# Last stage rebuilt, and another passage to the routed experts

**Trace summary.** The page is one execution under the profiler, slowest core; times in us unless marked ns, Lnnn a source line. Parts: engine busy times, 40 slices in busy tenths (PEclk is TensorE's granted clock), DMA queues, the critical chain, the costliest instruction groups (busy, mean ns, idle before and its releaser), DMA issues. The chain is left out here.

```text
span 2195.1 us, 34827 instructions
## 1 busy us (share of the span) xinstructions
PE 1887.2 (86%) x9947; PEld 1197.3 (55%) x9948; DVE 1278.2 (58%) x3104; ACT 821.7 (37%) x1372; POOL 685.0 (31%) x770
## 2 busy tenths in 40 slices
PE   4799989999898999889999994999999859999850
PEld 0555544655434655435645432777777648888740
DVE  3356666356566356665466626555556746655578
ACT  1335555145453255453255532222222124555300
POOL 0101115001125011133011242544445679510364
PEclk8789999899999899999899996999999979999975
DMA  6312231222212222403122214222221478644577
GB/s 207 82 30 55 48 101 59 69 58 59 68 50 69 58 59 59 116 1 110 30 58 59 63 58 178 91 92 91 91 91 58 153 247 263 207 150 153 179 263 271
DMA packets 107274, 230.66 MB, mean 105 GB/s; under 512 B 23384, under 2 KB 23384, under 8 KB 107116
## 3 DMA queue, kind: packets, MB, share of 16 engines
q1 hardware_dynamic: 82160, 167.94, 25.7%
q0 software_dynamic: 14848, 50.34, 6.8%
q10 hardware_dynamic: 10112, 10.51, 1.6%
HBM read 112.28 MB, written 66.12 MB: 81 GB/s over the span
## 5 line engine op out<-in xcount | busy, mean ns | idle before, releaser
L401 ACT ACTIVATE pr<-sc 128x1024 f32<-128x1024 f32 (+3 forms) x384 | 308.1, 811 | 264.6 <-PE sc L670 244.5
L325 POOL TENSOR_SCALAR_AFFINE_SELECT pr<-pr 128x256 f32<-128x256 f32 x256 | 105.7, 413 | 952.9 <-ACT pr L401 952.7
L690 PE MATMUL O<-pr,V 128*32 128x512 f32 (+3 forms) x3072 | 328.3, 501 | 14.5 <-ACT oD L413 14.5
L514 DVE TENSOR_REDUCE mx<-ring 128x1 f32<-128x512 f32 x256 | 169.7, 679 | 240.6 <-PE ring L645 239.0
L510 DVE CUSTOM_DVE_ANT_0 ring<-ring,mask 128x512 f32<-128x512 f32 (+3 forms) x512 | 240.9, 512 | 66.8 <-PE ring L645 64.7
L670 PE MATMUL sc<-stk 128*128 128x512 f32 (+3 forms) x768 | 244.6, 400 | 15.2 <-ACT pr L401 13.1
L670 PEld LDWEIGHTS sc<-stk 128*128 128x128 f32 x768 | 116.9, 191 | 255.4 <-ACT pr L401 154.6
L645 PE MATMUL ring<-stk 96*128 96x512 f32 (+3 forms) x768 | 216.3, 381 | 10.2 <-DVE mx L510 4.3
L645 PEld LDWEIGHTS ring<-stk 96*128 96x128 f32 x768 | 144.1, 202 | 57.1 <-DVE mx L510 18.9
L636 PE MATMUL ring<-hhi,whi 128*128 128x512 f32 x256 | 112.4, 439 | 27.1 <-DVE hlo L489 15.2
L539 DVE RECIPROCAL oD<-oD 128x128 f32<-128x128 f32 x128 | 117.7, 935 | 28.4 <-ACT oD L413 28.4
(11 more groups left out here) (278 smaller groups left out, 3844.1 us busy)
## 6 DMA issues: line engine op xcount, KB each, us to landing
stk<-st SPq DMA_DIRECT2D x384, 128.0 KB, 2.4
x_e<-xs SPq DMA_DIRECT2D x79, 256.0 KB, 2.7
ys<-y_e SPq DMA_DIRECT2D x79, 256.0 KB, 2.1
xt<-in_L_attn_x_dram ACTq DMA_DIRECT2D x16, 512.0 KB, 6.4
st<-in_L_attn_x_dram SPq DMA_DIRECT2D x32, 256.0 KB, 2.7
x1d<-pr SPq DMA_DIRECT2D x32, 256.0 KB, 2.0
raw_e<-in_L_ffn_w_up_dram POOLq DMA_DIRECT2D x16, 512.0 KB, 5.1
raw_e<-in_L_ffn_w_down_dram POOLq DMA_DIRECT2D x16, 512.0 KB, 6.2
```

Source lines behind the costliest of these rows:

```text
L325: nc.gpsimd.affine_select(out=t, in_=t, compare_op=ALU.is_ge, fill=0.0, base=0, pattern=[[0, 2], [1, P]], channel_multiplier=-1).then_inc( ...
L401: nc.scalar.activation(pr[:, g % PRB, :, off:], sc[g % 2][:, :, off:], ACT.Exp, scale=SCALE).then_inc(exp_done, 1)
L514: nc.vector.tensor_reduce(mx[:, heads[0]:heads[-1] + 1, qt, part], bank[:, 0:len(heads) * w].rearrange("p (e k) -> p e k", e=len(heads)), ...
L690: last = nc.tensor.matmul(O[row:row + 32, off:], V[:, col:col + DH], pr[:, g % PRB, e, off:], start=(i == 0), stop=(i == 4 * c + 3))
```

**Timings so far.**

| what | value |
|---|---|
| time, median of 3 runs | 2197.07 us (2196.78 to 2199.55) |
| the profiled execution's own time | 2196.82 us |
| its span | 2195.1 us |
| PE busy | 1887.2 us (86%) |
| DVE busy | 1278.2 us (58%) |
| ACT busy | 821.7 us (37%) |
| POOL busy | 685.0 us (31%) |
| GpSimd's last addition of the shared stage starts | 1758.20 us |
| first instruction of the last stage in the chain of waits (PE) | 2059.87 us |
| first gather of the last stage is issued | 2062.15 us |

**Reference program.**

```python
h = _layernorm(x) * (1 + ca) + sa
x = x + ga * _L0_attn_ref(h, ...)
h = _layernorm(x) * (1 + cb) + sb
topk_indices, topk_weights = _router(h, router_weight, e_bias)     # 2 of 16 experts
routed = sum over the 2 experts of weight * (relu(h @ w_up[e]) ** 2 @ w_down[e])
shared = relu(h @ shared_up) ** 2 @ shared_down
return x + gb * (routed + shared)
```

**Change tried.**

- Row numbers: VectorE makes them for all 32 tiles at the end of the routed stage, into `slots`.
- Last stage: ScalarE makes the squares (`Square`) and the first weighted term of each tile outside the late chunk; VectorE makes the low parts and three operations per tile; GpSimd issues gathers only, tile by tile, up to eight tiles ahead. All gate rows are loaded once, base rows per tile. The late chunk moves from fourth to sixth place, and its down product has four PSUM banks in place of two.
- Passage to the routed stage: the first three loads of `xs` rows are issued by SyncE inside the shared stage, once all scatters have landed; GpSimd's splitting of the first expert's weights moves behind the additions of the last chunk.

```diff
+def load_expert_rows(nc, K, t, at):
+
+    row = nc.sync.value_load(K.xrow[0:1, t:t + 1] if isinstance(t, int) else K.xrow[0:1, bass.ds(t, 1)], min_val=0, max_val=ROWS - P)
+    nc.sync.dma_start(K.x_e[:, at % XR, :], K.xs[bass.ds(row, P), :]).then_inc(K.x_in[at % XR], 16)
...
             for i in range(2):
+                sp.wait_ge(sent[i], NCH * TPC * 16)
+            sp.wait_ge(K.listed, 1)
+            for t in range(AHEAD):
+                load_expert_rows(nc, K, t, t)
+            for i in range(2):
                 sp.wait_ge(y_out[i], LATE * TPC // 2 * 16 + PRIMED)
...
-                if b is None:
-                    pool.wait_ge(K.raw_in[0], 32)
-                    split_high(nc, K, 0, 0)
-                    split_low(nc, K, 0, 0)
...
+                if b is None:
+                    pool.wait_ge(K.raw_in[0], 32)
+                    split_high(nc, K, 0, 0)
+                    split_low(nc, K, 0, 0)
...
+                nc.vector.tensor_copy(K.xrow[0:1, :], tp[0][0:1, 1, 0:NET]).then_inc(K.listed, 1)
                 nc.vector.tensor_copy(K.eid[0:1, :], tp[0][0:1, 0, 0:NET])
-                nc.vector.tensor_copy(K.xrow[0:1, :], tp[0][0:1, 1, 0:NET])
...
-            for t in range(AHEAD):
-                load(t - 2 * AHEAD, 2 * AHEAD, (t - 2 * AHEAD) % XR)
...
+            bx = lambda v: v.unsqueeze(1).unsqueeze(1).broadcast_to([P, 2, NTILE, E])
+            nc.vector.tensor_tensor(mine[:, :, :, :], K.choice[:, :, :].unsqueeze(3).broadcast_to([P, 2, NTILE, E]),
+                                    bx(K.order_e[:, :]), ALU.is_equal).then_inc(moving, 1)
+            dve.wait_ge(moving, 1)
+            nc.vector.tensor_tensor(mine[:, :, :, :], mine[:, :, :, :], bx(K.shift[:, :]), ALU.mult).then_inc(moving, 1)
+            dve.wait_ge(moving, 2)
+            nc.vector.tensor_reduce(moved[:, :, :], mine[:, :, :, :], AX.X, ALU.add).then_inc(moving, 1)
+            dve.wait_ge(moving, 3)
+            nc.vector.tensor_tensor(moved[:, :, :], K.slots[:, :, :], moved[:, :, :], ALU.subtract).then_inc(moving, 1)
+            dve.wait_ge(moving, 4)
+            nc.vector.tensor_copy(K.slots[:, :, :].bitcast(u32), moved[:, :, :])
...
-    ORDER = (0, 1, 2, LATE, 3, 4, 5, 6)
-    AT = ORDER.index(LATE)
+    ALU, ACT = mybir.AluOpType, mybir.ActivationFunctionType
+    ORDER = (0, 1, 2, 3, 4, LATE, 5, 6)
+    AT = ORDER.index(LATE) * TPC
...
+            def load(n):
+                rows, t = K.x1d if late(n) else K.part, tile_of(n)
+                sp.dma_start(base[:, n % DEEP, :], rows[t * P:(t + 1) * P, :]).then_inc(base_in[n // TPC % 2], 16)
+
+            def gates(b):
+                sp.dma_start(gb[:, b, :], K.modd[b:b + 1, GB, :].broadcast_to([P, D])).then_inc(gb_in[min(b, 1)], 16)
+
+            gates(0)
+            for n in range(TPC):
+                load(n)
+            gates(1)
+            for n in range(TPC, DEEP):
+                load(n)
+            gates(2)
+            gates(3)
+            for n in range(NTILE):
+                t = tile_of(n)
+                sp.wait_ge(z_ready, n + 1)
+                sp.dma_start(K.out[t * P:(t + 1) * P, :], z[:, n % DEEP, :]).then_inc(out_sent[n // TPC % 2], 16)
+                if n + DEEP < NTILE:
+                    load(n + DEEP)
...
-            for k in range(NCH):
-                pool.wait_ge(idx_ready, k + 1)
-                apart(pool)
-                if k == 1:
-                    for m in range(FC):
-                        low(m)
-                        if m < TPC:
-                            gather(k, 2 * m)
-                            gather(k, 2 * m + 1)
-                else:
-                    for n in range(2 * TPC):
-                        gather(k, n)
+            for n in range(NTILE):
+                if n >= DEEP:
+                    pool.wait_ge(both_done, n - DEEP + 1)
+                t = tile_of(n)
+                for c in range(2):
+                    nc.gpsimd.indirect_dma_start(out=g[:, n % DEEP, c, :], out_offset=None, in_=K.ys,
+                                                 in_offset=bass.IndirectOffsetOnAxis(ap=K.slots[:, c, t:t + 1].bitcast(u32), axis=0))\
+                        .then_inc(g_in[n % DEEP], 16)
 
...
-            for m in range(FC + 1):
-                if m < FC:
-                    act.wait_ge(up_done, m + 1)
-                    if m >= 2:
-                        act.wait_ge(sq_ready, m - 1)
-                    nc.scalar.activation(relu[:, m % 2, :], upb[m % 2][:, :], ACT.Relu).then_inc(relu_ready, 1)
-                if m >= 1:
-                    act.wait_ge(sq_ready, m)
-                    nc.scalar.activation(ahi[:, m - 1, :], sq[:, (m - 1) % 2, :], ACT.Copy).then_inc(ahi_ready, 1)
+            def first_term(n):
+                if n >= DEEP:
+                    act.wait_ge(out_sent[n // TPC % 2], n // DEEP * (TPC * 16))
+                act.wait_ge(g_in[n % DEEP], n // DEEP * 32 + 32)
+                t = tile_of(n)
+                nc.scalar.activation(z[:, n % DEEP, :], g[:, n % DEEP, 0, :], ACT.Identity, scale=K.wts[:, 0, t:t + 1]).then_inc(weighted, 1)
+
+            for m in range(FC):
+                act.wait_ge(up_done, m + 1)
+                if m >= 2:
+                    act.wait_ge(sq_ready, m - 1)
+                nc.scalar.activation(relu[:, m % 2, :], upb[m % 2][:, :], ACT.Relu).then_inc(relu_ready, 1)
+                act.wait_ge(relu_ready, m + 1)
+                if m >= 4:
+                    act.wait_ge(alo_ready, m - 3)
+                nc.scalar.activation(sq[:, m % 4, :], relu[:, m % 2, :], ACT.Square).then_inc(sq_ready, 1)
+                act.wait_ge(sq_ready, m + 1)
+                nc.scalar.activation(ahi[:, m, :], sq[:, m % 4, :], ACT.Copy).then_inc(ahi_ready, 1)
+                if m >= 2:
+                    first_term(m - 2)
+            for n in range(FC - 2, NTILE):
+                if not late(n):
+                    first_term(n)
 
...
-            def square(m):
-                dve.wait_ge(relu_ready, m + 1)
-                if m >= 2:
-                    dve.wait_ge(alo_ready, m - 1)
-                nc.vector.tensor_tensor(sq[:, m % 2, :], relu[:, m % 2, :], relu[:, m % 2, :], ALU.mult).then_inc(sq_ready, 1)
-
-            def tile(k, j):
-                par, n = k % 2, k * TPC + j
-                if j == 0:
-                    dve.wait_ge(gb_in[par], k // 2 * 16 + 16)
-                    dve.wait_ge(base_in[par], k // 2 * 16 + 16)
-                    if k >= 2:
-                        dve.wait_ge(out_sent[par], k // 2 * (TPC * 16))
-                dve.wait_ge(g_in[par][j], k // 2 * 32 + 32)
-                zj = z[:, par, j, :]
-                if k == AT:
-                    dve.wait_ge(dn_done, j + 1)
-                    nc.vector.scalar_tensor_tensor(zj, g[:, par, j, 0, :], w[:, par, 0, j:j + 1], dnb[j % 2][:, :], ALU.mult, ALU.add)\
-                        .then_inc(first_done, 1)
+            def low(m):
+                dve.wait_ge(ahi_ready, m + 1)
+                nc.vector.tensor_tensor(alo[:, m, :], sq[:, m % 4, :], ahi[:, m, :].bitcast(f32), ALU.subtract).then_inc(alo_ready, 1)
+
+            def tile(n):
+                s, t = n % DEEP, tile_of(n)
+                zs = z[:, s, :]
+                if late(n):
+                    if n >= DEEP:
+                        dve.wait_ge(out_sent[n // TPC % 2], n // DEEP * (TPC * 16))
+                    dve.wait_ge(g_in[s], n // DEEP * 32 + 32)
+                    dve.wait_ge(dn_done, n - AT + 1)
+                    nc.vector.scalar_tensor_tensor(zs, g[:, s, 0, :], K.wts[:, 0, t:t + 1], dnb[n - AT][:, :], ALU.mult, ALU.add)\
+                        .then_inc(with_shared, 1)
+                    dve.wait_ge(with_shared, n - AT + 1)
                 else:
-                    nc.vector.tensor_scalar(zj, g[:, par, j, 0, :], w[:, par, 0, j:j + 1], None, ALU.mult).then_inc(first_done, 1)
-                dve.wait_ge(first_done, n + 1)
-                nc.vector.scalar_tensor_tensor(zj, g[:, par, j, 1, :], w[:, par, 1, j:j + 1], zj, ALU.mult, ALU.add).then_inc(both_done, 1)
+                    dve.wait_ge(weighted, scaled_by_act(n) + 1)
+                nc.vector.scalar_tensor_tensor(zs, g[:, s, 1, :], K.wts[:, 1, t:t + 1], zs, ALU.mult, ALU.add).then_inc(both_done, 1)
+                if n % TPC == 0:
+                    dve.wait_ge(gb_in[min(ORDER[n // TPC] // 2, 1)], 48 if ORDER[n // TPC] > 1 else 16)
                 dve.wait_ge(both_done, n + 1)
-                nc.vector.tensor_tensor(zj, zj, gb[:, par, :], ALU.mult).then_inc(gated, 1)
+                nc.vector.tensor_tensor(zs, zs, gb[:, ORDER[n // TPC] // 2, :], ALU.mult).then_inc(gated, 1)
+                dve.wait_ge(base_in[n // TPC % 2], n // DEEP * (TPC * 16) + TPC * 16)
                 dve.wait_ge(gated, n + 1)
-                nc.vector.tensor_tensor(zj, zj, base[:, par, j, :], ALU.add).then_inc(z_ready, 1)
-
-            indices(0)
-            indices(1)
-            for k in range(NCH):
```

(93 more changed lines are left out.)

**Forecast.** The prediction took transfers to bound the last stage, at 95 us plus some 7 us of closing. With 34 us less there and 4 us less in the passage it forecast 2160 us, between 2147 and 2176.

**Effect.** New time over old: 0.9821, so faster.

| | before | changed |
|---|---|---|
| time, median | 2197.41 us (4 runs, 2196.78 to 2199.55) | 2157.78 us (4 runs, 2153.72 to 2161.05) |
| span of the profiled execution (its own time) | 2195.1 us (2196.82) | 2154.8 us (2156.61) |
| TensorE's first product of the last stage | 2059.87 us | 2053.64 us |
| from there to the end | 135.2 us | 101.2 us |
| start of the first gather to start of the last | 2062.15 to 2178.8 us | 2054.34 to 2144.1 us |

The ratio is 0.9821 (95% interval 0.9806 to 0.9836): 1.8% faster, some 39.6 us. Of the 40.3 us between the two spans, 34.0 lie inside the last stage and 6.2 ahead of it; 1.0 of the 6.2 was there before the passage (the same low part of the shared expert started at 1705.80 us before and at 1704.80 us after).

The account below looks back on a forecast made before the run.

Parts of the forecast that it names:

- The last stage was to give 34 us: Last stage: 95 us from the first gather plus some 7 us of closing, ending at about 2161 instead of 2195.
- the passage was to give 4 us: Passage to the routed experts: early row loads and GpSimd's splits moved off the router's operations save perhaps 4 us together.
- What then limits is the transfers: Last stage after the change: 33.6 MB of gathers, base tiles and stores at 340 to 381 GB/s, 88 to 99 us.
- taken as 7: End of the last stage: last landing, operations, store and closing take some 7 us after the 95 us.
- The mis-sized term: Last stage, GpSimd: 64 gathers alone, 67.4 us busy and some 81 us with the 0.3 us between two.
- its 1.65 us: Last stage: VectorE's gate multiplications took up to 1.65 us beside GpSimd's low parts, against 0.70 later.
- the early row loads: Passage to the routed experts: first row loads issued ahead of the block's end save about 2.5 us.
- the splits: Passage: GpSimd's weight splits, 7 us, moved behind the last addition, where GpSimd waited anyway; 1.5 us of gain given to them.
- The first gather: Start of the last stage: the first gather begins about 3 us earlier because the row numbers are ready.
- ScalarE's squares and first terms: Last stage: ScalarE takes over squares and first terms, work of some 20 us.
- The 18 us at a share of 0.96: Last stage before the change: DMA engines 96% busy at 324 GB/s, placed in the stage's second half.
- The shared expert was to be ready ahead of its tiles: Last stage: TensorE's shared expert ends ahead of its tiles, now at place 20 instead of 12.

**Why the prediction was right, and which step of it failed.**

**The time.** 2160 us were forecast (2147 to 2176) and 2157.8 us measured. The last stage was to give 34 us and gave 34.0 (135.2 us to 101.2, from TensorE's first product to the end); the passage was to give 4 us and gave about 5. Both sums came out; two of the steps behind them did not, as told below.

**The main cause.** Before, the last stage went by two streams that held each other up. GpSimd issued 64 gathers (67.4 us) and made the shared expert's low parts between them (11.8 us), with waits of 9.2 us for high parts and 7.9 us for row numbers; VectorE made four operations a tile, eight squares and eight sets of row numbers, 102.9 us busy in 123. The change took the low parts off GpSimd and the squares, first terms and most row-number work off VectorE. Moving squares and low parts alone, in the kernel before, took the time from 2195.5 to 2181.6 us and the stage from 135.2 to 120.3. VectorE was then busy for 94.4 of 108 us. The rest of the change takes that to 72.8 of 86 us, and the stage to 101.2. Putting only the first terms back on VectorE cost 6.6 us (3.8 in the stage), and only the low parts back on GpSimd 8.2 us (9.9 in the stage).

**What gave nothing.** Gathers and base loads released by chunks of four tiles, as before, took 2156.6 us; the late chunk in its old place with two PSUM banks took 2157.5 us. Both are inside the changed kernel's own runs (2153.7 to 2161.1); the second lies 3.5 us above it by the ratios to the kernel before, with overlapping intervals, so a cost of some us isn't excluded. They mattered at most in the old arrangement, where GpSimd stood 7.6 us behind the late chunk (9.0 with squares and low parts moved). How the last 19 us of the stage divide between first terms, row numbers and those waits was not separated further.

**The step that failed: "What then limits is the transfers."** The forecast took 33.6 MB at 340 to 381 GB/s, 88 to 99 us, chose 95, and gave GpSimd's issue 81 us. The transfers did run at 386 to 395 GB/s with a DMA share of 1.03. But with 24 of the 32 base loads left out, and 270 to 290 GB/s moved at a share of 0.85 to 0.92, the stage took the same 101.2 us. GpSimd's issue limits: 90.9 us from first to last gather, with no other wait in it than the pause of 0.3 us behind each and 0.3 us in all for a free buffer. The sum came out right by luck: the true limit lay inside the range worked out for the wrong one, and the 9.6 us from the last gather's issue to the end, taken as 7, made up part of the rest.

**The mis-sized term.** 81 us for the issue was added up wrong: 67.4 us for 64 gathers and 63 pauses of 0.3 us make 86.3. It also supposed that a gather keeps its time of before. The gathers took 71.7 us in all, the pauses 18.9 as forecast. The stretch comes from VectorE: with its gate multiplication and base addition left out (all transfers kept), a gather took 992 ns in place of 1121, the 64 were through in 82.7 us, and the kernel took 2149.9 us. The six gathers behind the opening one (1.05 us) took 0.95 to 0.98 us: none of them began inside an operation of VectorE with more than 0.08 us to run. Of the 64, 45 did and were held to its end; with the two operations left out only 11 were.

**GpSimd's arithmetic beside VectorE.** The forecast said that the gate multiplication would lose its 1.65 us; its mean fell from 913 ns to 692. The Trainium skill's page "SBUF — State Buffer", section "Who interferes with whom", says that a VectorE instruction with two SBUF inputs and a GpSimd instruction that reads SBUF exclude each other, and the later one waits. The trace agrees in the main: before, each of GpSimd's eight low parts (1.3 to 1.6 us) had one long operation of VectorE beside it, seven gate multiplications of 1.63 to 2.08 us and a base addition of 1.95, and six of the eight began after the low part and ended some 0.55 us behind it. The other two began 0.10 and 0.21 us ahead of it by the profile and were held all the same. The forecast read the longest as 1.65 us.

**The passage: right sum, wrong parts.** 2.5 us were given to the early row loads and 1.5 us to the splits. Without the splits beside them, three VectorE operations of the router took 0.62 us in place of 6.81, and everything after followed 6 to 7 us earlier, 1.0 us of it older than the passage; GpSimd's first work behind the block's end came 4.3 us earlier. The early loads took away two waits of TensorE, 2.7 us at the block's end and 5.2 us ahead of its second tile, so that, with the block's end earlier too, its first expert product started 12.2 us earlier. About half of that lead was lost again: VectorE waited 5.6 us for the fourth expert's weights, since GpSimd's splits could begin only 4.3 us earlier (1768.56 us against 1772.86). The last stage's start kept 6.2 us. With the old passage alone put back, loads and splits both, the kernel took 2162.5 us, 4.7 more; how these 4.7 us divide between the two was not run, and only the traces suggest that the splits gave most of what was kept. The splits moved behind the last addition cost nothing, as forecast: GpSimd still waited 6.4 us at the block's end.

**Small terms.** The first gather was to start 3 us earlier through the ready row numbers; from TensorE's first product it moved from 2.3 us to 0.7, by 1.6. ScalarE's squares and first terms were taken as some 20 us and took 25.1, off the path. The 18 us at a share of 0.96 that the forecast put into the stage's second half (2110 to 2128 us) lie in its first half, 50 to 68 us from its start. The shared expert was to be ready ahead of its tiles: its last product started at 2100.2 us, its first tile at 2118.1.

**What to carry to other kernels.**

A DMA share of 1.03 and a stream without a pause can stand in the same window; which of them sets the pace is found by taking bytes away or by adding work, and here taking a fifth of the bytes away won nothing. Where an engine does nothing but issue gathers, count each us of other work on it as a us of time (here 10.2 us of low parts cost 9.9), and count the stretch that neighbours put on each issue. Arithmetic on GpSimd belongs where VectorE isn't on the path: four operations of GpSimd, 7 us long, held three short ones of VectorE for 6 us.

**What the runs showed of the hardware.**

- An indirect gather's issue on GpSimd took 0.95 us with VectorE idle, and up to 1.47 us, with a median of 1.09, once VectorE was at its tiles. It isn't slowed throughout: it waits for the one VectorE operation that was running when it began. From the changed kernel:

```profile
2118.07 0.74 DVE L1883 SCALAR_TENSOR_TENSOR z_f<-g_f,wts,dnf 128x512 f32<-128x512 f32 x1
2118.49 0.96 POOL L1839 DMA_INDIRECT g_f<-ys,slots  x1 [0.30 <-issue]
2118.84 0.75 DVE L1888 SCALAR_TENSOR_TENSOR z_f<-g_f,wts,z_f 128x512 f32<-128x512 f32 x1
2119.70 0.69 DVE L1892 TENSOR_TENSOR z_f<-z_f,gb_f 128x512 f32<-128x512 f32 x1
2119.75 1.47 POOL L1839 DMA_INDIRECT g_f<-ys,slots  x1 [0.30 <-issue]
```

- The second gather began 0.05 us into a gate multiplication, which ended at 2120.39, and it ended 0.83 us behind that, at 2121.22. Of the 64 gathers, 45 began 0.05 us or more inside a VectorE operation with both inputs in SBUF that had over 0.13 us to run, and all 45 ended 0.82 to 0.84 us after its end. The other 19 took 0.95 to 0.98 us, the opening one 1.05. Among these are gathers that an operation joined within 0.04 us of their start or later, and the four at the late chunk (the first above), inside an operation that reads one of its inputs from PSUM.
- So what counts is how often a gather begins inside such an operation, and not how many there are. With one operation a tile 11 of 64 were held (mean 992 ns). With a fourth operation a tile (first terms on VectorE) only 29 were (1056 ns), less than the 45 of the changed kernel with three (1121 ns).
- The Trainium skill's page "SBUF — State Buffer", section "Who interferes with whom", says that a probe didn't see a `tensor_tensor` stall a DMA that GpSimd issues. For GpSimd's plain loads the trace agrees: two issues of expert weights that began 0.09 and 0.04 us into a VectorE operation with two SBUF inputs, with 0.34 and 0.38 us of it to run, took 0.77 us, the median of all 16. Two cases are a thin test. The gathers were held. They also read a column of row numbers from SBUF, and an operation that reads SBUF on GpSimd is what the rule of two SBUF inputs, cited further up from that section, names; that it is this read which waits is not shown.
- The 16 DMA engines moved 402 GB/s over 20 us, loads, gathers and stores together, all between HBM and SBUF. The Trainium skill's page "DMA: Bandwidth & Descriptors", section "Specifications", gives about 358 GB/s as the HBM limit of one core, and its section "Measured" says that this is a core's share with both cores of the HBM domain streaming and has up to 425 GB/s for a core alone. One core ran here, and the trace agrees with the latter.
